# Both norms of the first routed FFN from one variance, with the joint scaling on ScalarE

### What does this kernel compute?

```python
def _layernorm(x, axis=-1, eps=1e-05):
    m = jnp.mean(x, axis=axis, keepdims=True)
    v = jnp.var(x, axis=axis, keepdims=True)
    return (x - m) / jnp.sqrt(v + eps)

def _L0_ffn_ref(x, centroids, w1, b1, w2, b2, gamma, beta):
    feats = x.reshape(-1, d)
    aff = feats @ centroids.T
    eid = jnp.argmax(aff, axis=1)
    mu = jnp.mean(feats, axis=-1, keepdims=True)
    var = jnp.var(feats, axis=-1, keepdims=True)
    xhat = (feats - mu) * jax.lax.rsqrt(var + EPS)
    out = jnp.zeros_like(feats)
    for e in range(E):
        mask = (eid == e).astype(feats.dtype)[:, None]
        h = xhat * gamma[e] + beta[e]
        y = feats + jax.nn.relu(h @ w1[e] + b1[e]) @ w2[e] + b2[e]
        alpha = jax.nn.sigmoid(feats @ centroids[e])[:, None]
        out = out + mask * (alpha * y + (1.0 - alpha) * feats)
    return out.reshape(B, S, d)

x = x + _L0_ffn_ref(_layernorm(x, axis=-1), L0_ffn_centroids, ...)
```

### Which lines change?

In L0f the second norm's statistics are no longer taken from the normed rows. `stats(g)` makes two variances from one set of statistics: v + eps for the first norm, and v (1 + eps) + eps squared for both together. `root(g)` takes both at once (8 elements to a partition in place of 4), and so do the four refinement steps in `apply(g)`. `apply(g)` then makes an offset (minus the mean times the joint factor; two small instructions, of which one is waited for) and writes `xn` as before. The rows for the experts are made by ScalarE, in `second_norm(g)`: four activations Identity(x * joint factor + offset) from X into `row`. On ScalarE, `second_norm(g - 1)` stands ahead of the copy of group g to `xT`, and the last one behind the last copy. POOL waits for `row` as before, now from ScalarE. For L1f and L2f the same instructions are issued as before.

```diff
-        if two_norms:
-            NORMED = ((0, 0), (0, 1), (1, 0), (1, 1), (0, 2), (1, 2), (0, 3), (1, 3))
-            ROOTS_FIRST = ((0, 1, 2), (3, 4), (5, 6), (7,))
-        else:
-            NORMED = ((0, 0), (0, 1), (0, 2), (0, 3))
-            ROOTS_FIRST = ((0, 1), (2,), (3,), ())
+        ROOTS_FIRST = ((0, 1), (2,), (3,), ())
...
-                def root(n, k, g):
-                    act.wait_ge(s["ln_mv"], n + 1)
-                    step(a(lnv[:, k, group(g)], var[:, k, group(g)], ACT.Ln))
-                    a(r0[:, k, group(g)], lnv[:, k, group(g)], ACT.Exp, scale=-0.5).then_inc(s["ln_r0"], 1)
+                def root(g):
+                    act.wait_ge(s["ln_mv"], g + 1)
+                    step(a(lnv[:, :, group(g)], var[:, :, group(g)], ACT.Ln))
+                    a(r0[:, :, group(g)], lnv[:, :, group(g)], ACT.Exp, scale=-0.5).then_inc(s["ln_r0"], 1)
+
+                def second_norm(g):
+
+                    act.wait_ge(s["ln_shift"], g + 1)
+                    for t in range(g * QT, (g + 1) * QT):
+                        ins = a(row[:, t, 0:D], core.X[:, t, :], ACT.Identity, scale=rstd[:, 1, t:t + 1], bias=offset[:, t:t + 1])
+                    ins.then_inc(s["row_ready"], 1)
 
                 for g in range(NQ):
                     for n in ROOTS_FIRST[g]:
-                        root(n, *NORMED[n])
+                        root(n)
+                    if two_norms and g > 0:
+                        second_norm(g - 1)
                     act_copy(core, act, xT[:, g * QT * P:(g + 1) * QT * P], PS[:, XT_BANK + g, :], s["xT_psum"], g + 1, s["xT_ready"])
+                if two_norms:
+                    second_norm(NQ - 1)
...
-                    v.tensor_scalar(var[:, k, group(g)], mv[:, k, group(g), 1], EPS, None, ALU.add).then_inc(s["ln_mv"], 1)
-
-                def apply(k, g, ready):
-                    dve.wait_ge(s["ln_r0"], NORMED.index((k, g)) + 1)
+                    if two_norms:
+                        step.mark(v.tensor_scalar(var[:, 1, group(g)], mv[:, group(g), 1], 1.0 + EPS, EPS * EPS, ALU.mult, ALU.add))
+                    v.tensor_scalar(var[:, 0, group(g)], mv[:, group(g), 1], EPS, None, ALU.add).then_inc(s["ln_mv"], 1)
+
+                def apply(g):
+                    dve.wait_ge(s["ln_r0"], g + 1)
                     q = group(g)
-                    step(v.tensor_tensor(nsq[:, k, q], r0[:, k, q], r0[:, k, q], ALU.mult))
...
+                    step(v.tensor_tensor(nsq[:, :, q], r0[:, :, q], r0[:, :, q], ALU.mult))
...
+                    if two_norms:
+                        step(v.tensor_tensor(offset[:, q], mv[:, q, 0], rstd[:, 1, q], ALU.mult))
+                        v.tensor_scalar(offset[:, q], offset[:, q], -1.0, None, ALU.mult).then_inc(s["ln_shift"], 1)
                     for t in range(g * QT, (g + 1) * QT):
-                        src, dst = (tile(t), xn) if k == 0 else (xn[:, t, 0:D], row)
-                        ins = v.tensor_scalar(dst[:, t, 0:D], src, mv[:, k, t, 0:1], rstd[:, k, t:t + 1], ALU.subtract, ALU.mult)
-                    ins.then_inc(s[ready], 1)
-                    if k == 0 and two_norms:
-                        dve.wait_ge(s[ready], g + 1)
+                        ins = v.tensor_scalar(xn[:, t, 0:D], tile(t), mv[:, t, 0:1], rstd[:, 0, t:t + 1], ALU.subtract, ALU.mult)
+                    ins.then_inc(s["xn_ready" if two_norms else "row_ready"], 1)
...
-                stats(0, 0)
-                stats(0, 1)
+                stats(0)
+                stats(1)
                 for g in range(NQ):
-                    if two_norms:
-                        apply(0, g, "xn_ready")
-                        stats(1, g)
-                    else:
-                        apply(0, g, "row_ready")
+                    apply(g)
                     if g > 0:
                         route(g - 1)
                     if g > 0 and g + 1 < NQ:
-                        stats(0, g + 1)
-                    if two_norms:
-                        apply(1, g, "row_ready")
+                        stats(g + 1)
                     if g > 0:
                         place(g - 1)
```

More of the change, by code:

```diff
@@ L104 @@
         aT_psum aT_ready xb_ready x_done ln_stats ln_sum ln_var ln_log ln_scale""".split(),
-    "experts": """row_ready gate_psum lg_ready gate_mask sofar_ready cum_psum cum_used pos_ready tot_psum plan_ready pads
+    "experts": """row_ready ln_shift gate_psum lg_ready gate_mask sofar_ready cum_psum cum_used pos_ready tot_psum plan_ready pads
         id_ready gexp_in gexp_out xsT_psum xsT_ready w1_ready h_psum h_ready h_last last_psum y_ready out_row""".split()
@@ L1093, in experts @@
         norms = 2 if two_norms else 1
-        st6, mv = sb("st6", [P, norms, TT, 6]), sb("mv", [P, norms, TT, 2])
+        st6, mv = sb("st6", [P, TT, 6]), sb("mv", [P, TT, 2])
         var, lnv, r0, nsq, rstd = (sb(n, [P, norms, TT]) for n in ("var", "lnv", "r0", "nsq", "rstd"))
+        offset = sb("offset", [P, TT])
         row = sb("row", [P, TT, D + 1])
@@ L1301, in _, with stats @@
                 tile = lambda t: core.X[:, t, :]
-                def stats(k, g):
-                    src = tile if k == 0 else lambda t: xn[:, t, 0:D]
+                def stats(g):
                     for t in range(g * QT, (g + 1) * QT):
-                        step.mark(v.bn_stats(st6[:, k, t, :], src(t)))
+                        step.mark(v.bn_stats(st6[:, t, :], tile(t)))
                     dve.wait_ge(s["dve_step"], step.n)
                     for t in range(g * QT, (g + 1) * QT):
-                        step.mark(v.bn_aggr(mv[:, k, t, :], st6[:, k, t, :]))
+                        step.mark(v.bn_aggr(mv[:, t, :], st6[:, t, :]))
@@ L1310, in stats @@
                     dve.wait_ge(s["dve_step"], step.n)
-                    v.tensor_scalar(var[:, k, group(g)], mv[:, k, group(g), 1], EPS, None, ALU.add).then_inc(s["ln_mv"], 1)
-                def apply(k, g, ready):
-                    dve.wait_ge(s["ln_r0"], NORMED.index((k, g)) + 1)
-                    q = group(g)
-                    step(v.tensor_tensor(nsq[:, k, q], r0[:, k, q], r0[:, k, q], ALU.mult))
-                    step(v.tensor_tensor(nsq[:, k, q], nsq[:, k, q], var[:, k, q], ALU.mult))
-                    step(v.tensor_scalar(nsq[:, k, q], nsq[:, k, q], -0.5, 1.5, ALU.mult, ALU.add))
-                    step(v.tensor_tensor(rstd[:, k, q], r0[:, k, q], nsq[:, k, q], ALU.mult))
-                    for t in range(g * QT, (g + 1) * QT):
-                        src, dst = (tile(t), xn) if k == 0 else (xn[:, t, 0:D], row)
-                        ins = v.tensor_scalar(dst[:, t, 0:D], src, mv[:, k, t, 0:1], rstd[:, k, t:t + 1], ALU.subtract, ALU.mult)
-                    ins.then_inc(s[ready], 1)
-                    if k == 0 and two_norms:
-                        dve.wait_ge(s[ready], g + 1)
+                    if two_norms:
+                        step.mark(v.tensor_scalar(var[:, 1, group(g)], mv[:, group(g), 1], 1.0 + EPS, EPS * EPS, ALU.mult, ALU.add))
@@ new lines, in stats @@
+                    v.tensor_scalar(var[:, 0, group(g)], mv[:, group(g), 1], EPS, None, ALU.add).then_inc(s["ln_mv"], 1)
+                def apply(g):
+                    dve.wait_ge(s["ln_r0"], g + 1)
+                    q = group(g)
+                    step(v.tensor_tensor(nsq[:, :, q], r0[:, :, q], r0[:, :, q], ALU.mult))
+                    step(v.tensor_tensor(nsq[:, :, q], nsq[:, :, q], var[:, :, q], ALU.mult))
+                    step(v.tensor_scalar(nsq[:, :, q], nsq[:, :, q], -0.5, 1.5, ALU.mult, ALU.add))
+                    step(v.tensor_tensor(rstd[:, :, q], r0[:, :, q], nsq[:, :, q], ALU.mult))
+                    if two_norms:
+                        step(v.tensor_tensor(offset[:, q], mv[:, q, 0], rstd[:, 1, q], ALU.mult))
+                        v.tensor_scalar(offset[:, q], offset[:, q], -1.0, None, ALU.mult).then_inc(s["ln_shift"], 1)
+                    for t in range(g * QT, (g + 1) * QT):
+                        ins = v.tensor_scalar(xn[:, t, 0:D], tile(t), mv[:, t, 0:1], rstd[:, 0, t:t + 1], ALU.subtract, ALU.mult)
+                    ins.then_inc(s["xn_ready" if two_norms else "row_ready"], 1)
```

### What did one profiled run look like?

The page is one execution under the profiler, slowest core; times in us unless marked ns, Lnnn a source line. Parts: engine busy times, 40 slices in busy tenths (PEclk is TensorE's granted clock), DMA queues, the critical chain, the costliest instruction groups (busy, mean ns, idle before and its releaser), DMA issues. The chain is left out here.

```text
span 1639.7 us, 30474 instructions
## 1 busy us (share of the span) xinstructions
PE 1207.7 (74%) x9049; PEld 789.0 (48%) x9049; DVE 1001.0 (61%) x4165; ACT 664.8 (41%) x1558; POOL 581.0 (35%) x1112
## 2 busy tenths in 40 slices
PE   3789899994393589999963948639378468894786
PEld 2456555542392355655533936439266324542332
DVE  5678777754675577887626735557557366654332
ACT  2356554452141155666531423204344336663221
POOL 3544488982341454455203433234101222210000
PEclk8799999997596799999975968859777658997798
DMA  5444755510112434554201140011100142310000
GB/s 180 127 125 142 226 169 169 165 37 16 39 55 68 143 109 136 179 165 148 72 10 41 56 158 1 26 38 58 47 1 0 46 146 86 100 34 1 0 0 26
DMA packets 139966, 137.07 MB, mean 84 GB/s; under 512 B 12240, under 2 KB 109136, under 8 KB 139680
## 3 DMA queue, kind: packets, MB, share of 16 engines
q1 hardware_dynamic: 131200, 110.62, 22.1%
q0 software_dynamic: 8608, 24.55, 4.6%
HBM read 83.32 MB, written 49.18 MB: 81 GB/s over the span
## 5 line engine op out<-in xcount | busy, mean ns | idle before, releaser
L839 ACT ACTIVATE L0a_Pr<-PS 128x512 f32<-128x512 f32 (+1 forms) x256 | 136.8, 547 | 137.8 <-PE PS L741 88.9
L839 ACT ACTIVATE L1a_Pr<-PS 128x512 f32<-128x512 f32 (+1 forms) x256 | 136.0, 547 | 99.3 <-PE PS L741 50.4
L556 POOL TENSOR_TENSOR L0a_PG<-L0a_Pr,L0a_G 128x512 f32<-128x512 f32 x80 | 105.8, 1326 | 26.3 <-issue 13.1
L962 DVE CUSTOM_DVE_ANT_0 L1a_junk<-PS,L1a_neg 128x256 bf16<-128x256 f32 x256 | 94.8, 420 | 29.4 <-PE PS L714 29.1
L714 PE MATMUL PS<-L0a_Kst,Qm 128*128 128x256 bf16 (+1 forms) x512 | 94.5, 271 | 17.9 <-DVE L0a_mx L962 10.5
L714 PE MATMUL PS<-L1a_Kst,Qm 128*128 128x256 bf16 (+1 forms) x512 | 93.5, 269 | 17.2 <-DVE L1a_mx L962 9.8
L965 DVE TENSOR_REDUCE L3x_mx<-PS 128x2 f32<-128x512 f32 x128 | 84.3, 686 | 28.9 <-PE PS L714 28.3
L962 DVE CUSTOM_DVE_ANT_0 L0a_junk<-PS,causal_q 128x128 bf16<-128x128 f32 (+1 forms) x256 | 78.5, 353 | 36.3 <-PE PS L714 35.6
L962 DVE CUSTOM_DVE_ANT_0 L1a_junk<-PS,causal_q 128x128 bf16<-128x128 f32 (+1 forms) x256 | 78.4, 352 | 36.3 <-PE PS L714 35.6
L736 PE MATMUL PS<-Qm,L0a_Kst 128*128 128x512 bf16 (+1 forms) x256 | 91.4, 357 | 10.6 <-DMA Qm<-L0a_mT 7.0
L736 PE MATMUL PS<-Qm,L1a_Kst 128*128 128x512 bf16 (+1 forms) x256 | 90.5, 354 | 7.1 <-DMA Qm<-L1a_mT 4.0
(11 more groups left out here) (739 smaller groups left out, 3236.8 us busy)
## 6 DMA issues: line engine op xcount, KB each, us to landing
Qm<-q_image SPq DMA_DIRECT2D x160, 128.0 KB
sorted_in<-zeros POOLq DMA_DIRECT2D x16, 516.0 KB, 4.2
L0a_Kst<-k_image SPq DMA_DIRECT2D x64, 128.0 KB
ffn_w_<-L_ffn POOLq DMA_DIRECT2D x32, 256.0 KB, 3.5
L1a_Kst<-k_image SPq DMA_DIRECT2D x64, 128.0 KB
ffn_w_<-L_ffn SPq DMA_DIRECT2D x16, 256.0 KB, 6.7
L3x_Kst<-k_image SPq DMA_DIRECT2D x32, 128.0 KB
k_image<-L0a_kpart SPq DMA_DIRECT2D x16, 192.0 KB, 2.5
```

Source lines behind the costliest of these rows:

```text
L556: g.tensor_tensor(PG[:, V_ % GATED_RING, :].rearrange("p (h q) -> p h q", h=2), Pr[:, V_ % RING, :].rearrange("p (h q) -> p h q", h=2), G[ ...
L839: a(Pr[:, V_ % RING, 0:2 * nq], PS[:, T_BANK + v % 2, 0:2 * nq], ACT.Exp, scale=SCALE)\
L962: ins = v.tensor_tensor_reduce(junk[:, tt, par, 0:nk], scored[:, par], off, 1.0, LOWEST, ALU.add, ALU.max, mx[:, i % 2, tt, par, hp:hp + 1])
```

### How long did it take before?

| | before |
|---|---|
| median of three runs | 1643.38 us (1641.6 to 1647.49) |
| the profiled execution | 1641.8 us, span 1639.7 us |
| PE, busy share of the span | 74% |
| VectorE | 61% |
| ScalarE | 41% |
| POOL | 35% |
| mean granted clock of PE | 0.848 of 2.4 GHz |

### What was predicted before the run?

VectorE was taken to set the pace in L0f before the sorted rows load. 9.36 us removed, less 1.6 added and 0.1 for scatters, saves 7.7: from 1642.6 to 1634.9, predicted as 1635.0, range 1631 to 1639.5.

### Did it help?

The edit saved 0.64% of the run time.

| | before | after |
|---|---|---|
| median, nine runs each | 1646.16 us (1641.42 to 1647.76) | 1633.46 us (1628.74 to 1639.71) |
| ratio, 95% interval | | 0.9936 (0.9915 to 0.9956) |
| the profiled execution | 1641.8, span 1639.7 | 1639.71, span 1637.8 |
| L0f, the changed stage, in it | 121.8 | 113.1 |

The kernel is faster; 1635.0 was forecast. The profiled execution of after is the longest of its nine, so its span lies only 1.9 under that of before although the changed stage is 8.7 shorter: other stages, whose instructions are the same in both, were longer (L2a by 2.9, L3x and L3f by 3.5).

A forecast was written before the change was run, and what follows sets the result against it.

The forecast's parts named there:

- What goes and comes on VectorE: In L0f up to group 2's cast: 9.36 us of second norm leaves the path, 1.6 of added steps comes.
- the lower bound: L0f's four root refinements on 8 elements instead of 4: free at best, 0.03 us each at worst, 0.01 taken.
- The hidden statistics: Second norm's statistics of groups 1 to 3 in L0f: already hidden in the wait for logits, so removal saves nothing.
- The move to ScalarE: Four joint scalings per group in L0f, 1.65 us on ScalarE: costed at nothing, 6.6 if every cover fails.
- the bound of 1.65: Rows for POOL in L0f's groups 0 and 1 come up to 1.65 us after their positions.
- The cover ahead of the gate: Between the xT copy and PE's gate weights in L0f: 1.0 us left after the scaling, beyond it groups 1 and 2 pay.
- What is late next: POOL's last eight scatters still end L0f's first part, 0.1 us lost; VectorE's idle before the first turned block loses 0.8.
- The sum: Whole change, in L0f: 9.36 less 1.6 less 0.1 gives 7.7 us saved, bounds 7.4 to 7.9.
- 1: Rival on L0f's VectorE: all removed work counts, the three hidden statistics too, 12.2 us saved, 1630.4; chance 0.03.
- 3: Rival in L0f: ScalarE becomes the bound and its covers fail, 2.2 us lost, 1637.1; chance 0.04.
- 4: Rival on ScalarE: activation tables are swapped for roots and norms, slower, 1663; chance 0.02.
- rival 2: PE's clock rise in block stages shifts: 1633.4 or some 1632, chance 0.14; or 1636.5 to 1638, chance 0.11.

The follow-up runs named there:

- second executions: The kernel before and the changed kernel, each profiled once more without edit; retimed medians 1640.38 us before and 1633.32 us after, ratio 0.9955.
- double scaling: Changed kernel with each group's four ScalarE scalings issued twice, the first set into a spare buffer; copy to cast 31.36 us, first load at 43.9.
- spare statistics: Changed kernel with the second norm's old statistics of groups 1 to 3 put back on VectorE, read by nobody; ratio 0.9956 to the kernel before.
- padded stage: Changed kernel with 39 small waited VectorE steps added at the start of L0f; 1642.24 us, ratio 1.0002 to the kernel before.
- the early gate: Changed kernel with PE gating each group right after its own turn in three routed FFNs, ScalarE reordered; 1626.61 us, ratio 0.9891 to the kernel before.
- both kernels with the rows on VectorE: Changed kernel with the joint scaling on VectorE, no offset: right after each first norm, ratio 0.9959; all inside waits for logits, ratio 0.9954.
- the count ahead of the gate: Kernel with the early gate, but the previous group's count put before that gate on TensorE; 1617.42 us, ratio 0.9851 to the kernel before.

### Why the prediction came out right

Point by point, in the order of its sum:

- *What goes and comes on VectorE*: 9.36 less 1.6 was expected, 7.8; the cast came 8.02 earlier (7.98 in the second executions of both kernels). The small miss is in the added part. The second variance takes 0.08 (392.07 to 392.15) and the offset 0.28 (393.02 to 393.30), as priced, but the four steps on 8 elements take 0.80 (392.22 to 393.02) where those on 4 took 0.79 (400.23 to 401.02 in the earlier trace rows): free, the lower bound. So L0f lies 1.34 above its twin L1f (30.40 against the 29.06 of before), 0.33 per group and not 0.39. VectorE is busy for 28.89 up to the first load, where 30 was said.
- *The hidden statistics*: taken as free; the wait for the logits is 2.71, as in the twin, and putting them back costs nothing.
- *The move to ScalarE*: costed at nothing, and it cost nothing on the path beyond the offset steps that the first term holds. Rows are later against their positions than the bound of 1.65: POOL starts group 1 at 414.27, while the positions alone (cast at 412.04), with the lag of 0.44 seen in group 2 (419.48 to 419.92), would have let it start at 412.48. It is 1.8, and what is left of the idle time ahead of group 2 is 0.91, where about 1 was said. The cover ahead of the gate is 1.0, shown by the double scaling.
- *What is late next*: the eight scatters take 8.95, 0.1 more, as said. From the last scatter's start to the first load it is 2.94, before 2.80; in the second executions it is 2.81 and 3.00, so this 0.14 is scatter and no cost of the change. The wait of the first turned block falls from 2.57 to 1.77, by the 0.8 named.
- *The sum*: 7.7 expected, with bounds of 7.4 to 7.9; 7.79 measured at the first load, and 8.05 between the second executions (50.70 and 42.65). That the first pair agrees to 0.1 is partly luck: the 0.14 of scatter takes back a part of the 0.2 by which the added part was priced too dear.
- *The rivals*: 1 falls by the spare statistics, and 3 by the double scaling, since a single scaling leaves 1.0 of cover. 4 falls: ScalarE loads no table between 0.74 and 1159.23 in the profile of after. Of rival 2 the half that concerns L0f was seen (4.70 at half clock in place of 7.10), but the padded stage shows that it is not the shift that brings it.

What was not worked out: the forecast's place in time took the middle of four executions of before. These scatter by more than the terms that were argued over, and the two comparisons here put the gain at 12.7 and at 7.1. That 1633.46 lies only 1.5 under the 1635.0 forecast is luck too: the nine runs of before lie 3.6 above the 1642.6 that the forecast started from, and the difference of the medians is 5.0 more than was said. What the prediction had right is the stage, not the whole.

### What carries over to other kernels?

Work that is taken off the busiest engine pays only where it stood ahead of the last thing waited for; a twin stage without that work, in the same profile, gives the sum and its hidden part at once. Where an engine is idle for a wait that another engine's issue order makes, turning that order can be worth more than thinning the work: here the two orders together, PE's and ScalarE's, brought 16 over three stages, about 5 of it in L0f, and the second norm 8 in L0f alone. When one wait is removed, look at what its queue now puts behind it (here the counts) before adding up the gain.

### What did the runs show of the hardware?

- Stages with the same instructions differ between executions: over the eleven profiled ones L0a took from 217.0 to 224.0, L1a from 204.7 to 209.6, L3x and L3f together from 345.5 to 349.4. A change of 8 in 1640 is safer read in its stage than in a few medians.
- The rise of TensorE's granted clock from 0.50 (1.2 GHz) in L0f's blocks came in one of two places. The first second-layer matmuls at full clock (eight in 1.06, against 1.4 to 1.9 for those that begin ahead of the rise) start 5.3 to 5.6 after the first block's turn in after, after again, spare statistics, padded and the early gate, and 7.8 to 8.6 after it in before (twice), both kernels with the rows on VectorE, double scaling and the count ahead of the gate. The part from the first load of sorted rows to the first load of the blocks' results is 57.1 to 57.6 in the first five and 57.7 to 58.6 in the others. It does not follow the stage's length. All four executions without scaling on ScalarE have the late rise, but two of the seven with it have it too, so what decides it stays open. The Trainium skill ("TensorE: Matmul & The Clock Gate", section "Part 1: The HAM clock gate") says that the amount of work at the lower clock varies between runs of one kernel. The two executions of before agree with each other here, and so do the two of after, so no run here shows that for one kernel.
